# GpSimd's expert steps as loops, with the row indices copied into a small ring

## The chip, the cores and the metric

One core of a Trainium2 chip runs the whole kernel in one launch. The metric is the device time of one execution in microseconds (us), as the median of several runs.

## The reference, cut to what matters

```python
x = x + xattn(layernorm(x), ctx, ctx)      # x, ctx: (64, 128, 256), float32
x = x + moe(layernorm(x))                  # on the 64 * 128 = 8192 rows

def moe(h):                                # E = 8 experts, K = 2 of them for each row
    logits = h @ router_w.T
    probs  = softmax(top 2 of logits)
    y[e]   = gelu(h @ w1[e].T + b1[e]) @ w2[e].T + b2[e]      # 256 -> 512 -> 256
    return sum over the 2 chosen experts of probs * y[e]
```

The attention scores of a batch entry are 256x256, and their softmax goes over the 64 batch entries. So there are two passes over the scores before the attention itself, and then the experts.

## The kernel before, in words

The kernel has four parts: maximum of the scores, exponentials and their sum (with the transposes of the expert weights beside it), attention with the router, and the experts. The first three end at about 300 us of the span. The change lies in the last part.

**What the expert part does.** Each row of `x` (8192 of them) has been stored to a table in HBM, 514 words a row: the sum so far (256 words from `X2`), the normalised row as two float16 halves (from `XN`), and the two probabilities (from `PR`). There are two rounds, one for each choice of the router. In a round the rows are sorted by expert into blocks of 256 rows, called groups here; there are `GROUPS` = 39 of them in a round and `ALL` = 78 in both. VectorE computes for each group a list of row numbers, in the function `indices`: once before the first round (`indices(0)`, it counts `r_index` to 1) and once inside the first round for the second one (`indices(1)`, from a second list that TensorE adds up after its step 36, `list_tokens(1)`). The list is the tile `index`: four int32 words per partition for each group, two to load by (L519) and two to store by (L526; padding rows have a number out of bounds there, and the DMA leaves them out).

**One step of each engine.** All engines walk through steps 0 to 81. In step i
- GpSimd (POOL) issues the two indirect DMAs that load the rows of group i (L519), and the two that store the rows of group i-4 (L526);
- TensorE (PE) multiplies group i-3 with w1 (L665, 24 matmuls), transposes group i-2 (L676, 8) and multiplies group i-4 with w2 (L688, 24);
- ScalarE applies gelu to group i-3 (L1045) and copies the transposed rows (L1053);
- VectorE splits gelu's result in two float16 halves (L937, L939), adds b2 (L926) and adds the result to the rows (L953), which counts up `x_sum`.

In the first round the rows come from the first table and go to the second one; in the second round they come from the second table and go to the output. `row_buf` has `LANES` = 6 lanes of two tiles, and group g is in lane g % 6.

**What orders GpSimd's steps.** A load into a lane waits until both stores of that lane's last group have landed (`x_out`, L516). A store waits until VectorE has finished the group (`x_sum`, L523). PE's transposes wait for the rows (`x_rows_in`, L671). The second round reads what the first one stored, so in step 43 GpSimd waits for all stores of the first round (L502 to L504). Groups 39 to 42 have been started before that, with their normalised rows from the first table; in steps 43 to 45 their rows are loaded a second time, from the second table (`late_loads`, L505 to L511), and VectorE adds b2 to them only then (L946).

**How the steps are written.** `pipeline` and `expert_steps` (L76) write a body into loops: `expert_steps` writes steps 0 to 5 out, makes a loop of steps 6 to 35 (six at a time), writes out 36 to 47, makes a loop of 48 to 77, and writes out 78 to 81. PE, ScalarE and VectorE use it for the experts. GpSimd's expert steps are a plain Python `for` (L501), so all 82 are written out in its program, with constant counts and constant places in `index`. In a loop `i` is a register, `i + k` is the step, `live` says whether a part of the body is to be written for it, and `is_step` picks one step of the written-out ones. `wait_apart` (L114) waits in two instructions, one with the count and one with the constant 1. `after` waits only where the count is above 0.

Of the kernel before, what the change touches and what calls it, by code (L numbers as in the profile page):

```python
# [27 lines left out]
I32 = mybir.dt.int32  # L28
# [6 lines left out]
BATCH, ROWS, DIM = 64, 128, 256  # L35
# [5 lines left out]
SUB = GROUP // P  # L41
GROUPS = TOKENS // GROUP + EXPERTS - 1
TILES = GROUPS * SUB
ROUNDS = 2
# [4 lines left out]
X2 = 0  # L49
# [7 lines left out]
LANES = 6  # L57
L_TR, L_G1, L_G2 = 2, 3, 4
# [39 lines left out]
def round_of(i, k, lag, rnd):  # L98

    return (i + k - lag) // GROUPS if rnd is None else rnd  # L100


def live(i, k, lag, count):

    return not isinstance(i, int) or 0 <= i + k - lag < count


def after(eng, sem, count):

    if not isinstance(count, int) or count > 0:  # L110
        eng.wait_ge(sem, count)


def wait_apart(eng, sem, count):  # L114


    if not isinstance(count, int):
        eng.lower_val(count)
    eng.wait_ge(sem, 1)
    eng.wait_ge(sem, count)  # L120
# [12 lines left out]
def xattn_ffn(nc, x, ctx, router_w, w1, b1, w2, b2, out):  # L133
    w1_rows = w1.rearrange("e f h -> (e f) h")
    w2_rows = w2.rearrange("e h f -> (e h) f")
    out_rows = out.rearrange("b c l -> (b c) l")
    table = [nc.dram_tensor("rows_first", [TOKENS, ROW], F32, kind="Internal").ap(),
             nc.dram_tensor("rows_second", [TOKENS, ROW], F32, kind="Internal").ap()]
    table_b = table[0].rearrange("(b c) w -> b c w", c=ROWS)

    with ExitStack() as stack:  # L141
# [3 lines left out]
        def sem(name):  # L145
            return stack.enter_context(nc.semaphore(name))

        def sems(name, n):
            return [sem(f"{name}{i}") for i in range(n)]
# [129 lines left out]
        r_index = sem("r_index")  # L279
# [7 lines left out]
        def take(words, rows=P):  # L287
            taken[0] += words
            return slots[0:rows, taken[0] - words:taken[0]]
# [23 lines left out]
        listed = take(4 * TILES)  # L313
        token = take(TILES)
        empty = take(TILES)
        index = take(ROUNDS * GROUPS * 2 * SUB).bitcast(I32)
        past = take(ROUNDS * GROUPS * EXPERTS, 1)
        owner = take(ROUNDS * GROUPS, 1)
        owner_i = take(ROUNDS * GROUPS, 1).bitcast(I32)
        assert taken[0] <= 28 * 2 * ROW  # L320
        b2_all = take(EXPERTS * DIM)
        assert taken[0] <= 28 * 2 * ROW
# [9 lines left out]
        x_rows_in = sems("x_rows_in", LANES)  # L332
        x_late_in = sems("x_late_in", L_G2)
        x_out = sems("x_out", LANES)
        x_tr = sem("x_tr")
        x_xT = sem("x_xT")
        x_hid = sem("x_hid")
# [10 lines left out]
        def is_step(i, k, step):  # L348

            return isinstance(i, int) and i + k == step  # L350

        def is_late(g):

            return isinstance(g, int) and GROUPS <= g < GROUPS + L_G2

        def late_loads(step):

            first = step - L_G2 + (step > GROUPS + L_G2)
            return [g for g in range(first, step - L_G2 + 2) if is_late(g) and step >= GROUPS + L_G2]
# [78 lines left out]
        def _(pool):  # L438
# [59 lines left out]
            for r in range(RING):  # L498
                pool.wait_ge(a_stored[r], 16 * (PAIRS // RING))
            pool.wait_ge(r_index, 1)  # L500
            for i in range(ALL + L_G2):  # L501
                if i == GROUPS + L_G2:  # L502
                    for r in range(LANES):
                        pool.wait_ge(x_out[r], 32 * len(range(r, GROUPS, LANES)))  # L504
                for g in late_loads(i):  # L505
                    r = g % LANES
                    pool.wait_ge(x_rows_in[r], 32 * len(range(r, g + 1, LANES)))
                    pool.wait_ge(x_tr, g + 1)
                    for s in range(SUB):
                        pool.indirect_dma_start(row_buf[r * SUB + s], None, table[1],  # L510
                                                bass.IndirectOffsetOnAxis(ap=index[:, g * 4 + s:g * 4 + s + 1], axis=0)).then_inc(x_late_in[g - GROUPS], 16)  # L511
                if i < ALL:
                    g, r = i, i % LANES
                    if g == GROUPS:
                        pool.wait_ge(r_index, 2)
                    after(pool, x_out[r], g // LANES * 32)  # L516
                    source = table[1] if g >= GROUPS and not is_late(g) else table[0]
                    for s in range(SUB):
                        pool.indirect_dma_start(row_buf[r * SUB + s], None, source,  # L519
                                                bass.IndirectOffsetOnAxis(ap=index[:, g * 4 + s:g * 4 + s + 1], axis=0)).then_inc(x_rows_in[r], 16)  # L520
                if i >= L_G2:
                    g, r = i - L_G2, (i - L_G2) % LANES
                    pool.wait_ge(x_sum, g + 1)  # L523
                    for s in range(SUB):
                        rows = row_buf[r * SUB + s] if g < GROUPS else row_buf[r * SUB + s][:, X2:X2 + DIM]
                        pool.indirect_dma_start(table[1] if g < GROUPS else out_rows, bass.IndirectOffsetOnAxis(ap=index[:, g * 4 + 2 + s:g * 4 + 3 + s], axis=0), rows, None,  # L526
                                                bounds_check=TOKENS - 1, oob_is_err=False).then_inc(x_out[r], 16)
            for r in range(LANES):
                pool.wait_ge(x_out[r], 32 * len(range(r, ALL, LANES)))

# [543 lines left out]
```

## Time and profile before

| | us |
|---|---|
| median of 3 runs | 815.88 |
| lowest and highest run | 812.53, 817.51 |
| the profiled execution, its own time | 812.53 |
| span of the profiled execution | 810.7 |
| busy in it: TensorE | 738.9 |
| busy in it: VectorE | 616.6 |
| busy in it: GpSimd | 538.6 |
| busy in it: ScalarE | 387.1 |

The span goes from the first to the last instruction of the profiled execution; its own time is 1.8 us longer. The profile counts an indirect DMA of GpSimd as busy time of POOL from its start until it has been issued, not until its data has landed. PE is TensorE, PEld its weight loads, DVE VectorE, ACT ScalarE, POOL GpSimd, SP SyncE; a q behind the name is the engine's own queue, where register operations, branches and separate waits stand. L519 is line 519 of the kernel. "issue" is idle time in which the engine waited for nothing that the profile shows.

### The profile page before, as it was taken

The page shows a single profiled execution, that of the slowest core. Times are in us where ns is not written, and L with a number is a line of the kernel's source. Part 1 is how long each engine was busy: PE and PEld are TensorE (multiplying, and loading weights), DVE is VectorE, ACT ScalarE, POOL GpSimd, SP SyncE. Part 2 cuts the span into 40 slices and gives each one's busy share as a digit, 9 for nine tenths or more (in the row PEclk, how much of TensorE's full clock was granted, in tenths as well). Part 3 has the DMA queues.
Part 4 walks back from the last instruction along what each step waited for, and adds up shares of the span by engine and source line. Part 5 has one row for each costly group of instructions (what it writes and reads, how often), then busy time and mean ns, then how long its engine had stood idle before and what let it go on. Part 6 is the DMA issues. An engine that isn't in the chain of part 4 may idle for free. (4 is left out here: it accounts for less than half of the span.)

```text
span 810.7 us, 22177 instructions
## 1 busy us (share of the span) xinstructions
PE 738.9 (91%) x5931; PEld 645.2 (80%) x5932; DVE 616.6 (76%) x1520; ACT 387.1 (48%) x716; POOL 538.6 (66%) x658
## 2 busy tenths in 40 slices
PE   6999999599999845599999999999979999999995
PEld 4777888487788735499999999999958999999994
DVE  5998999899999966786676767637467676767664
ACT  3554666366677660245444444514434444444541
POOL 4664777687888720667777777727677777777764
PEclk9999999799999955699999999979999999999998
DMA  7887776257888650445655565535354545454430
GB/s 220 253 261 237 243 236 209 78 170 247 271 266 270 231 183 0 131 142 161 183 168 180 168 186 173 163 92 156 102 167 138 152 142 136 126 146 129 137 113 1
DMA packets 82201, 137.20 MB, mean 169 GB/s; under 512 B 10075, under 2 KB 55140, under 8 KB 82032
## 3 DMA queue, kind: packets, MB, share of 16 engines
q0 software_dynamic: 23104, 68.43, 28.3%
q1 hardware_dynamic: 59056, 68.26, 27.1%
q8 instruction: 22, 0.36, 0.2%
q14 instruction: 19, 0.16, 0.1%
HBM read 94.56 MB, written 47.59 MB: 175 GB/s over the span
## 5 line engine op out<-in xcount | busy, mean ns | idle before, releaser
L1045 ACT ACTIVATE work<-psum,b1T 128x256 f32<-128x256 f32 x312 | 131.0, 471 | 258.4 <-PE psum L665 258.2
L665 PE MATMUL psum<-work,w1T_high 128*128 128x256 f16 x1248 | 212.2, 275 | 2.8 <-ACT work L1053 2.8
L688 PE MATMUL psum<-w2T_high,slots 128*128 x1248 | 210.2, 274 | 1.0 <-issue 0.8
L665 PE MATMUL psum<-work,w1T_low 128*128 128x256 f16 x624 | 171.7, 275 | 0.0
L688 PE MATMUL psum<-w2T_low,slots 128*128 x624 | 170.9, 274 | 0.0
L937 DVE CAST slots<-work 128x512 f16<-128x512 f32 x156 | 68.6, 439 | 117.4 <-ACT work L1045 117.2
L665 PEld LDWEIGHTS psum<-work,w1T_high 128*128 x1248 | 123.2, 99 | 18.6 <-issue 3.3
L688 PEld LDWEIGHTS psum<-w2T_high,slots 128*128 128x128 f16 x1248 | 119.1, 98 | 14.7 <-issue 1.8
L546 PE MATMUL psum<-slots,work 128*128 (+1 forms) x512 | 124.0, 393 | 7.0 <-ACT slots L976 6.4
L519 POOL DMA_INDIRECT slots<-rows_first,slots x86 | 89.2, 1038 | 60.5 <-DVE slots L898 34.6
L526 POOL DMA_INDIRECT rows_second<-slots x78 | 83.5, 1070 | 54.8 <-issue 34.6
L546 PEld LDWEIGHTS psum<-slots,work 128*128 128x128 f32 x512 | 94.4, 193 | 31.8 <-issue 15.3
L939 DVE TENSOR_TENSOR slots<-work,slots 128x512 f16<-128x512 f32 x156 | 108.5, 696 | 5.4
L526 POOL DMA_INDIRECT out_x<-slots x78 | 82.2, 1054 | 42.5 <-issue 32.5
L1053 ACT ACTIVATE work<-psum 128x1024 f16<-128x1024 f16 x78 | 79.9, 1025 | 33.1 <-PE psum L676 33.1
L926 DVE SCALAR_TENSOR_TENSOR slots<-slots 128x256 f32<-128x256 f32 x156 | 68.8, 482 | 28.2 <-issue 13.9
L519 POOL DMA_INDIRECT slots<-rows_second,slots x70 | 69.6, 994 | 21.3 <-issue 21.0
L953 DVE SCALAR_TENSOR_TENSOR slots<-psum,slots 128x256 f32<-128x256 f32 x156 | 68.2, 478 | 3.6 <-PE psum L688 3.2
L618 PE MATMUL psum<-slots,work 128*128 (+1 forms) x256 | 66.0, 402 | 4.4 <-DVE slots L817 4.3
L665 PEld LDWEIGHTS psum<-work,w1T_low 128*128 x624 | 61.7, 99 | 7.7
L688 PEld LDWEIGHTS psum<-w2T_low,slots 128*128 128x128 f16 x624 | 61.3, 98 | 7.4
L478 POOL TENSOR_TENSOR smax<-slots,smax 128x768 f32<-128x768 f32 x31 | 52.3, 1687 | 19.1 <-ACT slots L983 17.7
(124 smaller groups left out, 1081.3 us busy)
## 6 DMA issues: line engine op xcount, KB each, us to landing
work<-in_ctx SPq DMA_DIRECT2D x96, 256.0 KB, 3.4
rows_first<-slots SPq DMA_DIRECT2D x32, 514.0 KB, 3.9
slots<-in_x SPq DMA_DIRECT2D x32, 256.0 KB, 3.9
work<-in_L_ffn_w SPq DMA_DIRECT2D x32, 256.0 KB, 3.2
work<-in_x SPq DMA_DIRECT2D x32, 256.0 KB, 3.2
slots<-rows_first,slots POOLq DMA_INDIRECT x86
rows_second<-slots POOLq DMA_INDIRECT x78
slots<-rows_second,slots POOLq DMA_INDIRECT x78, 3.7
```

The lines of the kernel that those rows point to most:

```text
L519: pool.indirect_dma_start(row_buf[r * SUB + s], None, source, bass.IndirectOffsetOnAxis(ap=index[:, g * 4 + s:g * 4 + s + 1], axis=0)).the ...
L526: pool.indirect_dma_start(table[1] if g < GROUPS else out_rows, bass.IndirectOffsetOnAxis(ap=index[:, g * 4 + 2 + s:g * 4 + 3 + s], axis=0 ...
L546: mm = pe.matmul(psum[:, r2, h * DIM:(h + 1) * DIM], ctx_ring[:, place, h * P:(h + 1) * P], slot(b, 0, DIM), start=True, stop=True)
L618: mm = pe.matmul(psum[:, 2 + r, j * DIM:(j + 1) * DIM], a_ctxT[:, 2 * r + j, h * P:(h + 1) * P], slot(m * 2 + j, h * DIM, DIM), start=(h = ...
L665: mm = pe.matmul(h, w1T[pw][:, f, c, bass.ds(e * P, P)], xT[r2][:, (px * HC + c) * GROUP:(px * HC + c + 1) * GROUP], start=(c == 0 and px ...
L688: mm = pe.matmul(y, act16[r2][pa][:, f * GROUP + s * P:f * GROUP + (s + 1) * P], w2T[pw][:, f, bass.ds(e * DIM, DIM)], start=(f == 0 and p ...
L926: last = dve.scalar_tensor_tensor(rows[:, X2:X2 + DIM], b2_all[:, bass.ds(e * DIM, DIM)], rows[:, PR + now:PR + now + 1], rows[:, X2:X2 + ...
L937: dve.tensor_copy(act16[r2][0][:, cols], act32[r2][:, cols]).then_inc(x_high, 1)
L939: dve.tensor_tensor(act16[r2][1][:, cols], act32[r2][:, cols], act16[r2][0][:, cols], ALU.subtract).then_inc(x_low, 1)
L953: last = dve.scalar_tensor_tensor(rows[:, X2:X2 + DIM], psum[:, 6 + r2, s * DIM:(s + 1) * DIM], rows[:, PR + now:PR + now + 1], rows[:, X2 ...
L1045: last = act.activation(act32[r2][:, f * GROUP:(f + 1) * GROUP], psum[:, 2 + 2 * r2 + f // 2, (f % 2) * GROUP:(f % 2 + 1) * GROUP], ACT.Ge ...
L1053: act.activation(xT[r2], psum[:, 0, :].bitcast(F16), ACT.Copy).then_inc(x_xT, 1)
```

## The change

GpSimd's expert steps go through `expert_steps` as the other engines' do: loops over steps 6 to 35 and 48 to 77, the rest written out. The DMAs of a loop's body take their indices from a fixed place, so at the end of each step GpSimd copies the next group's four words per partition from `index` into `ring_idx`, in the place of that group's lane (`indices_of`, one `tensor_copy` of 128x4 int32, it counts up `x_idx`). The next step's loads wait for it with `wait_apart(pool, x_idx, g + 1)`. The wait for the lane's stores (`x_out`) moves from in front of the loads to in front of this copy, at the end of the step before; so does the wait for the second list (`r_index` 2). The wait for `x_sum` becomes a `wait_apart`. The stores and the late loads read `ring_idx` too. `index` grows by one group, which the last copy reads and nothing uses, and `ring_idx` takes 24 words per partition, so that what is allocated after it in `slots` starts 28 words further on.

```diff
--- before.py
+++ after.py
@@ -313,10 +313,11 @@
         listed = take(4 * TILES)
         token = take(TILES)
         empty = take(TILES)
-        index = take(ROUNDS * GROUPS * 2 * SUB).bitcast(I32)
+        index = take((ROUNDS * GROUPS + 1) * 2 * SUB).bitcast(I32)
         past = take(ROUNDS * GROUPS * EXPERTS, 1)
         owner = take(ROUNDS * GROUPS, 1)
         owner_i = take(ROUNDS * GROUPS, 1).bitcast(I32)
+        ring_idx = take(LANES * 2 * SUB).bitcast(I32)
         assert taken[0] <= 28 * 2 * ROW
         b2_all = take(EXPERTS * DIM)
         assert taken[0] <= 28 * 2 * ROW
@@ -332,6 +333,7 @@
         x_rows_in = sems("x_rows_in", LANES)
         x_late_in = sems("x_late_in", L_G2)
         x_out = sems("x_out", LANES)
+        x_idx = sem("x_idx")
         x_tr = sem("x_tr")
         x_xT = sem("x_xT")
         x_hid = sem("x_hid")
@@ -498,33 +500,48 @@
             for r in range(RING):
                 pool.wait_ge(a_stored[r], 16 * (PAIRS // RING))
             pool.wait_ge(r_index, 1)
-            for i in range(ALL + L_G2):
-                if i == GROUPS + L_G2:
+
+            def indices_of(g, r):
+
+                pool.tensor_copy(ring_idx[:, r * 4:r * 4 + 4], index[:, bass.ds(g * 4, 4)]).then_inc(x_idx, 1)
+
+            indices_of(0, 0)
+
+            def group(i, k, n, rnd):
+                if is_step(i, k, GROUPS + L_G2):
                     for r in range(LANES):
                         pool.wait_ge(x_out[r], 32 * len(range(r, GROUPS, LANES)))
-                for g in late_loads(i):
-                    r = g % LANES
-                    pool.wait_ge(x_rows_in[r], 32 * len(range(r, g + 1, LANES)))
-                    pool.wait_ge(x_tr, g + 1)
-                    for s in range(SUB):
-                        pool.indirect_dma_start(row_buf[r * SUB + s], None, table[1],
-                                                bass.IndirectOffsetOnAxis(ap=index[:, g * 4 + s:g * 4 + s + 1], axis=0)).then_inc(x_late_in[g - GROUPS], 16)
-                if i < ALL:
-                    g, r = i, i % LANES
-                    if g == GROUPS:
-                        pool.wait_ge(r_index, 2)
-                    after(pool, x_out[r], g // LANES * 32)
-                    source = table[1] if g >= GROUPS and not is_late(g) else table[0]
+                if isinstance(i, int):
+
+                    for g in late_loads(i + k):
+                        r = g % LANES
+                        pool.wait_ge(x_rows_in[r], 32 * len(range(r, g + 1, LANES)))
+                        pool.wait_ge(x_tr, g + 1)
+                        for s in range(SUB):
+                            pool.indirect_dma_start(row_buf[r * SUB + s], None, table[1],
+                                                    bass.IndirectOffsetOnAxis(ap=ring_idx[:, r * 4 + s:r * 4 + s + 1], axis=0)).then_inc(x_late_in[g - GROUPS], 16)
+                if live(i, k, 0, ALL):
+                    g, r = i + k, k % LANES
+                    source = table[1] if round_of(i, k, 0, rnd) == 1 and not is_late(g) else table[0]
+                    wait_apart(pool, x_idx, g + 1)
                     for s in range(SUB):
                         pool.indirect_dma_start(row_buf[r * SUB + s], None, source,
-                                                bass.IndirectOffsetOnAxis(ap=index[:, g * 4 + s:g * 4 + s + 1], axis=0)).then_inc(x_rows_in[r], 16)
-                if i >= L_G2:
-                    g, r = i - L_G2, (i - L_G2) % LANES
-                    pool.wait_ge(x_sum, g + 1)
+                                                bass.IndirectOffsetOnAxis(ap=ring_idx[:, r * 4 + s:r * 4 + s + 1], axis=0)).then_inc(x_rows_in[r], 16)
+                if live(i, k, L_G2, ALL):
+                    g, r = i + k - L_G2, (k - L_G2) % LANES
+                    first = round_of(i, k, L_G2, rnd) == 0
+                    wait_apart(pool, x_sum, g + 1)
                     for s in range(SUB):
-                        rows = row_buf[r * SUB + s] if g < GROUPS else row_buf[r * SUB + s][:, X2:X2 + DIM]
-                        pool.indirect_dma_start(table[1] if g < GROUPS else out_rows, bass.IndirectOffsetOnAxis(ap=index[:, g * 4 + 2 + s:g * 4 + 3 + s], axis=0), rows, None,
+                        rows = row_buf[r * SUB + s] if first else row_buf[r * SUB + s][:, X2:X2 + DIM]
+                        pool.indirect_dma_start(table[1] if first else out_rows, bass.IndirectOffsetOnAxis(ap=ring_idx[:, r * 4 + 2 + s:r * 4 + 3 + s], axis=0), rows, None,
                                                 bounds_check=TOKENS - 1, oob_is_err=False).then_inc(x_out[r], 16)
+                if live(i, k, -1, ALL):
+
+                    if is_step(i, k, GROUPS - 1):
+                        pool.wait_ge(r_index, 2)
+                    after(pool, x_out[(k + 1) % LANES], n * 32 + (k + 1) // LANES * 32)
+                    indices_of(i + k + 1, (k + 1) % LANES)
+            expert_steps(pool, group)
             for r in range(LANES):
                 pool.wait_ge(x_out[r], 32 * len(range(r, ALL, LANES)))
```

## Rows read from the trace of the kernel before

**Rows 1.** The page: busy time by engine, and the chain that ended last by engine
```profile
PE 738.9 (91%) x5931; PEld 645.2 (80%) x5932; DVE 616.6 (76%) x1520; ACT 387.1 (48%) x716; POOL 538.6 (66%) x658
...
PE 24%; DMA 2%; issue 1%; DVE 1%; POOL 0%; DVEq 0%; POOLq 0%
```

**Rows 2.** Windows: per window busy time (x instructions) by engine, PE's granted clock, DMA share, GB/s
```profile
100.00:200.00 100.00, 89.22 (x490) 75.34 (x489) 95.42 (x218) 60.69 (x100) 74.36 (x76) 0.93 0.60 187
...
400.00:500.00 100.00, 100.00 (x988) 90.43 (x986) 69.73 (x142) 45.85 (x88) 72.35 (x72) 1.00 0.56 176
...
700.00:780.00 80.00, 80.00 (x793) 72.39 (x792) 55.45 (x114) 36.38 (x71) 57.94 (x57) 1.00 0.47 134
```

**Rows 3.** Chain of waits, second round: start, duration, what
```profile
614.88 0.45 PE psum L676 x8
...
620.57 0.45 PE psum L676 x8
```

**Rows 4.** Groups by line, expert stage: POOL's DMAs, busy, mean ns, idle before
```profile
L526 POOL DMA_INDIRECT out_x<-slots x78 | 82.2, 1054 | 42.5 <-issue 32.5 <-DVE slots L953 10.0
...
L519 POOL DMA_INDIRECT slots<-rows_second,slots x70 | 69.6, 994 | 21.3 <-issue 21.0 <-DVE slots L953 0.3
```

**Rows 5.** Timeline of POOL, second round, behind: start, duration, what, idle before
```profile
627.16 1.01 POOL L526 DMA_INDIRECT out_x<-slots  x1 [0.30 <-issue]
...
632.37 1.02 POOL L526 DMA_INDIRECT out_x<-slots  x1 [0.30 <-issue]
...
637.62 1.02 POOL L526 DMA_INDIRECT out_x<-slots  x1 [0.30 <-issue]
```

**Rows 6.** Timeline of all engines, one step of the second round
```profile
652.24 0.87 DVE L953 SCALAR_TENSOR_TENSOR slots<-psum,slots 128x256 f32<-128x256 f32 x2
...
652.39 0.98 POOL L519 DMA_INDIRECT slots<-rows_second,slots  x1 [0.30 <-issue]
...
653.97 1.01 POOL L526 DMA_INDIRECT out_x<-slots  x1 [0.60 <-issue]
...
660.21 0.61 PE L676 MATMUL psum<-ident,slots 128*128 128x128 f16 x8
```

**Rows 7.** One line, L510 (late loads): issue to landing
```profile
DMA to landing us min/median/max: 3.4/3.7/4.2
```

**Rows 8.** By line, POOL and its queue: duration min/median/max ns, first and last start
```profile
L454 POOL TENSOR_SCALAR minus<-mv x64: 217/218/561, 6.1 to 282.1; 128x2 f32<-128x2 f32 x64
...
L120 POOLq EVENT_SEMAPHORE  x64: 17/17/17, 5.7 to 281.3; - x64
...
L68 POOLq COMPARE_BRANCH  x20: 40/45/58, 23.6 to 277.3; - x20
```

**Rows 9.** Timeline of POOL, attention stage
```profile
240.65 0.56 POOL L454 TENSOR_SCALAR minus<-mv 128x2 f32<-128x2 f32 x1
241.28 0.71 POOL L456 TENSOR_TENSOR rstd<-veps,neg_half 128x2 f32<-128x2 f32 x1
```

**Rows 10.** Timeline of VectorE and POOL, first index list
```profile
324.46 0.24 DVE L898 SCALAR_TENSOR_TENSOR slots<-slots 128x78 int32<-128x78 f32 x1
...
325.71 1.41 POOL L519 DMA_INDIRECT slots<-rows_first,slots  x1 [34.60 <-DVE slots L898]
```

**Rows 11.** Chain of waits, change of rounds
```profile
580.31 0.04 POOLq L508
...
581.12 0.33 POOL slots L510
```

**Rows 12.** Timeline of POOL, change of rounds: stores and a load
```profile
548.11 1.02 POOL L526 DMA_INDIRECT rows_second<-slots  x1 [12.86 <-DVE slots L953]
...
554.53 1.02 POOL L526 DMA_INDIRECT rows_second<-slots  x1 [1.17 <-DVE slots L953]
...
576.79 1.01 POOL L526 DMA_INDIRECT rows_second<-slots  x1 [0.70 <-issue]
...
609.86 0.97 POOL L519 DMA_INDIRECT slots<-rows_second,slots  x1 [0.30 <-issue]
```

## The prediction

> **What bounds the kernel now.** I read the page first, then the stage by windows, then the waits, then GpSimd's timeline. On the page PE is busy 91% of the span and carries most of the chain that ended last; GpSimd (POOL) stands at 0% of that chain [rows 1]. The change touches only the expert stage (326 us to the end). By windows PE is busy for all of it there, at full clock [rows 2], and the chain goes from one group's transposes to the next's in 620.57 - 614.88 = 5.69 us [rows 3]. So the stage costs 5.69 us for each of the 78 groups as long as rows arrive in time. Who must keep up is POOL: it starts four indirect DMAs in each step, and these take 2 x 1.054 for the two stores and 2 x 0.994 for the two loads [rows 4], with 0.30 idle ahead of each: 4.10 + 1.20 = 5.30. Where POOL is behind and runs without a wait, two steps measure 5.21 and 5.25 [rows 5]. POOL thus has only 0.39 us to spare in a step of 5.69. The other number to carry is how early rows land: group 54's second load starts at 652.39, a load lands 3.7 after its start, so 656.1, and PE transposes that group at 660.21 [rows 6, 7]: 4.1 us early.
>
> **Removed.** The written-out list of 320 indirect DMAs with their waits. Nothing in the rows shows it to cost: between DMAs POOL idles 0.30 whether the list is new or not, and the same 0.30 stands inside steps all along [rows 5]. Gain 0, bounded by 0 and 1 us.
>
> **Loops.** The two loops add a branch each 6 steps. GpSimd's other loops show it at 0.045 [rows 8]; 10 passes, and partly beside running DMAs: 0 to 1 us, taken as 0. The loads' and stores' order and their waits for x_out and x_sum are where they were (x_out is now waited for at the end of the step before, directly after the same stores).
>
> **Added: one copy and one wait in each step.** After its two stores POOL copies four indices per partition, and the next load waits until that copy has counted up x_idx. Three pieces are not in the trace of this stage, and each is bounded by near rows.
> - The gap ahead of the copy: one small GpSimd operation follows another after 0.07 even when it waits for it (241.28 - 240.65 - 0.56) [rows 9]. I take 0.08; ends 0.07 and 0.30, the gap ahead of a DMA.
> - The copy: 128x2 operations last 0.217 alone and up to 0.561 beside a busy VectorE [rows 8]. I take 0.25.
> - From the count to the start of the load. `wait_apart` makes two waits; one of them is an instruction of its own, which the trace shows for the norm steps as 64 EVENT_SEMAPHOREs on GpSimd's queue [rows 8]. An instruction of its own stops the queue, so that the DMA behind it is prepared only afterwards. Two places show the price: the index list is ready at 324.70 and the first load starts at 325.71 (1.01); the waits for landed stores end at 580.31 and the late load starts at 581.12 (0.81) [rows 10, 11]. The store behind x_sum agrees: VectorE's pair of L953 ends at 653.11, the store starts at 653.97 (0.86) [rows 6]. I take 0.90.
>
> The load used to start 0.30 after the store; it now starts 0.08 + 0.25 + 0.90 = 1.23 after it. A step of POOL grows by 0.93 to 5.30 + 0.93 = 6.23. That is above 5.69, so POOL becomes the bound and PE waits for rows, d = 0.54 us a step once the early landing is used up. Queued behind the new wait on POOL are both loads and then both stores; PE waits for the loads, and nobody for the stores until the second round begins.
>
> **The sum**, for d = 0.54:
> - Start: the first load comes a copy later (0.35), and groups 1 to 3 come later by up to 2, PE being slow there anyway: 1.0.
> - First round: the rows of group 5 land 1.05 + 0.30 + 1.05 + 0.33 + 0.90 + 1.30 + 3.7 = 8.6 after the first store starts, and are due 6.24 (653.97 to 660.21) + 5.69 = 11.9 after it: 3.3 early. By group 34, the last before the second token list (some 13 us of PE's work in which POOL catches up), PE is late by 29 x 0.54 - 3.3 = 12.4.
> - After the list POOL's last stores of the round came at 548.11, 554.53 and, four steps on, 576.79 [rows 12]. The first step (6.42) hides a step of 6.23; the next four cost 4 x 6.23 = 24.9 in place of 22.3: 2.7. PE does not wait, but the second round begins only when these stores have landed.
> - Round change: two copies stand between the late loads, which the chain follows: 2 x 0.33 = 0.7. Their x_idx wait costs nothing, the late loads run in front of it.
> - Second round: group 46's rows land at 609.86 + 3.7 = 613.6 and are due at 614.88, 1.3 early [rows 3, 12]. A third copy and the wait (0.33 + 0.60) leave 0.4, and 31 further loads take 31 x 0.54 - 0.4 = 16.3.
> Together 1.0 + 12.4 + 2.7 + 0.7 + 16.3 = 33.1 us. Against the profiled execution (span 810.7, time 812.5) this is 845.6; that execution was the fastest of three whose median is 815.9, and on that median it is **849 us**.
> The ends: 5.21 + 0.07 + 0.22 + 0.81 - 0.30 = 6.01 makes d 0.32 and the sum 6.0 + 1.8 + 9.5 + 1.7 = 19, so 835. The dear end, 5.30 + 0.10 + 0.56 + 1.01 - 0.30 = 6.67, makes d 0.98 and 25.1 + 4.4 + 30.0 + 1.7 = 61, so 877.
>
> **Rivals.**
> 1. *The wait is hidden (not slower).* If POOL's queue prepares the load while the copy runs, the load starts 0.30 after the copy as after any instruction, and the step is 5.30 + 0.33 = 5.63, under 5.69. PE never waits; the start and the round change cost about 2: 818. For it: small operations that wait for the one before start after 0.07 [rows 9], so a count made by POOL itself is seen at once. Against it: the three measured releases of a DMA at 0.81 to 1.01 [rows 6, 10, 11], and that the wait is an instruction of its own [rows 8]. The point from which it decides is an added 0.39 us a step. Chance 0.10.
> The Trainium skill (Perfetto Trace Analysis, DMA Instruction — SWDGE (GPSIMD)) says that such a DMA is pushed into a wait queue and waits there while the sequencer goes on. By that rule the sum would be this rival's 818; rows 10 and 11 speak against it for a wait that stands ahead of the DMA.
> 2. *PE loses its clock as well.* PE would be busy 5.69 of 6.23, 91%. A window of the first stage with 89% has a clock of 0.93, against 1.00 with 100% [rows 2]. Were 7% of the 66 bound steps at half clock, each would cost a further 11.4 - 6.2 = 5.2: 66 x 0.07 x 5.2 = 24 more, 873. Against it: the waits are short (0.5) and evenly spaced. With it stands a dear copy (VectorE in the way, 0.56), which gives the same size. Chance 0.10.
> 3. *Faster*, because the short program saves loading: no idle time of POOL is put down to that, and PE has none to give back [rows 2]. 812 at best. Chance 0.02.
> The forecast has 0.78.
>
> **How the numbers follow.** A measurement of this kernel can tell about 1% (8 us) from no change. Forecast and rival 2 are slower by over 1% (0.88); rival 1 is within 1% (0.10); faster 0.02. The range goes from 831 (a little below the cheap end, still without rival 1) to 873 (rival 2's middle, near the dear end).
>
> **What the profile after would show.** Right: a copy of 128x4 on POOL 78 times at 0.2 to 0.4 us; loads starting about 0.9 after it; POOL's step 6.1 to 6.4 in both rounds with no wait for x_sum; PE idle ahead of its transposes, put down to the loads' DMA, 25 to 35 us in all; windows 400:500 and 700:780 with PE at 91%. Wrong: a load 0.3 after the copy and PE at 100% (rival 1); a granted clock under 1.00 in these windows (rival 2); a gap ahead of the copy far over 0.08, or idle time at each sixth step (the loop's branch), which would be terms that I set to nearly nothing.

## The result, and the profile after

| | before | after |
|---|---|---|
| median, us | 816.66 (4 runs) | 853.89 (4 runs: 850.11 to 856.7) |
| span of the profiled execution | 810.7 | 849.2 |

The ratio is 1.0465, with a 95% interval of 1.0418 to 1.0511; the medians lie 37.2 us apart. The forecast was 849 in a range of 831 to 873. I read the profile after in the order in which the prediction names its signs: page, windows, POOL's steps, waits, and then where PE fell behind.

The page: busy time by engine, and the chain that ended last, by engine and by line.
```profile
PE 751.6 (89%) x5931; PEld 642.1 (76%) x5932; DVE 622.8 (73%) x1520; ACT 388.0 (46%) x716; POOL 565.4 (67%) x737
...
issue 12%; POOL 12%; PE 3%; DMA 1%; POOLq 1%; DVE 0%; DVEq 0%; ACT 0%; ACTq 0%
```
The chain now runs over POOL and its issue time, 12% each, where before PE carried it [rows 1]. POOL has 79 instructions more, one copy for each group and one for the group that nothing uses. POOL's busy share hardly moves (66% to 67%): a share over the whole span does not show the new bound.

Windows of the expert stage, columns as in [rows 2].
```profile
400.00:500.00 100.00, 93.42 (x890) 80.80 (x891) 63.73 (x127) 41.15 (x79) 70.88 (x79) 1.00 0.50 158
700.00:780.00 80.00, 74.45 (x706) 63.71 (x704) 49.87 (x100) 33.14 (x65) 56.81 (x64) 1.00 0.42 122
```
PE is no longer busy throughout. Read its count beside its share: 890 matmuls in place of 988 is 90%, and 706 in place of 793 is 89%, while the busy share says 93%: the profile models the ends of matmuls, and short pauses vanish in them. Over the whole span the same 5931 matmuls are busy for 751.6 where they were for 738.9. The granted clock is 1.00 in both windows.

Timeline of POOL, a step and what follows it (start, duration, what, idle before).
```profile
405.61 0.21 POOL L506 COPY slots<-slots 128x4 int32 x1
406.91 1.00 POOL L528 DMA_INDIRECT slots<-rows_first,slots  x1 [1.08 <-issue]
...
409.50 1.06 POOL L536 DMA_INDIRECT rows_second<-slots  x1 [0.30 <-issue]
...
411.85 0.21 POOL L506 COPY slots<-slots 128x4 int32 x1
412.89 1.28 POOL L528 DMA_INDIRECT slots<-rows_first,slots  x1 [0.84 <-POOL slots L506]
```
In these steps POOL does not wait for VectorE any more: the store follows the load after 0.30, where before it stood 0.60 behind [rows 6]. The only idle time besides the 0.30 gaps is the one between copy and load: 0.84, and 1.08 in each third step (411.85 - 405.61 = 6.24 is one step; from store to store the mean of steps 5 to 36 is 6.29, of steps 48 to 77 6.30). The separate wait of the second step shown stands on POOL's queue directly behind the copy, which ends at 412.06 (view of line 120, window 412.0:412.3; a separate wait is an EVENT_SEMAPHORE):
```profile
L120 POOLq EVENT_SEMAPHORE  x1: 17/17/17, 412.1 to 412.1; - x1
```
The load starts 0.8 behind that wait.

POOL's groups by line in the expert stage: busy, mean ns, idle before.
```profile
L528 POOL DMA_INDIRECT slots<-rows_first,slots x85 | 92.3, 1085 | 51.1 <-issue 25.9 <-POOL slots L506 24.9 <-DVE slots L970 0.3
...
L528 POOL DMA_INDIRECT slots<-rows_second,slots x70 | 74.3, 1061 | 40.9 <-issue 21.2 <-POOL slots L506 19.7
L506 POOL COPY slots<-slots 128x4 int32 (+1 forms) x78 | 24.5, 314 | 0.0
```
The copy's line has no idle time ahead of it at all, and the loads have 51.1 + 40.9 = 92 us; the 70 loads of the second round had 21.3 before and have 40.9 now [rows 4]. The view of line 506 says who waited for the copy:
```profile
L506 POOL COPY slots<-slots x79: 186/288/2229, 323.5 to 828.5; 128x4 int32 x60, 128x4 int32<-128x4 int32 x19
...
  POOL slots L528: 68.2, 75
```
PE's waits ahead of its transposes in the expert stage, after and then before (windows 326:849 and 326:811; engine, line, releaser: us in total, times, longest):
```profile
PE psum L693 <- DMA slots<-rows_first,slots: 12.6, 8, 9.1
...
PE psum L693 <- DMA slots<-rows_second,slots: 12.4, 9, 6.1
```
```profile
PE psum L676 <- DMA slots<-rows_first,slots: 8.9, 1, 8.9
...
PE psum L676 <- DMA slots<-rows_second,slots: 5.4, 3, 2.7
```
So 25.0 us of PE's idle time are put down to the loads' DMA, but 14.3 of them were there before: 10.7 are new. A further 12.7 are the longer busy time of the same matmuls over the whole span (751.6 - 738.9). Idle time alone understates the loss; the starts of the transposes date it.

**Where PE fell behind.** Every group has one start of its eight transposes, so their starts, side by side, date the loss. Timeline of PE, groups 10, 34, 42, 43, 45, 46 and 77, after:
```profile
387.00 0.62 PE L693 MATMUL psum<-ident,slots 128*128 128x128 f16 x8
539.35 0.62 PE L693 MATMUL psum<-ident,slots 128*128 128x128 f16 x8 [0.18 <-DMA slots<-rows_first,slots]
597.80 0.61 PE L693 MATMUL psum<-ident,slots 128*128 128x128 f16 x8
609.74 1.04 PE L693 MATMUL psum<-ident,slots 128*128 128x128 f16 x8 [6.08 <-DMA slots<-rows_second,slots]
627.72 0.45 PE L693 MATMUL psum<-ident,slots 128*128 128x128 f16 x5 [2.77 <-DMA slots<-rows_second,slots]
635.50 0.61 PE L693 MATMUL psum<-ident,slots 128*128 128x128 f16 x8
829.36 0.61 PE L693 MATMUL psum<-ident,slots 128*128 128x128 f16 x8
```
The same groups before:
```profile
388.33 0.61 PE L676 MATMUL psum<-ident,slots 128*128 128x128 f16 x8
524.81 0.61 PE L676 MATMUL psum<-ident,slots 128*128 128x128 f16 x8
582.86 0.61 PE L676 MATMUL psum<-ident,slots 128*128 128x128 f16 x8
591.40 0.62 PE L676 MATMUL psum<-ident,slots 128*128 128x128 f16 x8 [2.69 <-DMA slots<-rows_second,slots]
608.56 0.45 PE L676 MATMUL psum<-ident,slots 128*128 128x128 f16 x5 [1.98 <-DMA slots<-rows_second,slots]
614.72 0.61 PE L676 MATMUL psum<-ident,slots 128*128 128x128 f16 x8
791.00 0.61 PE L676 MATMUL psum<-ident,slots 128*128 128x128 f16 x8
```
In the profiled execution after, the stages in front of the experts ended 1.4 us earlier (list ready at 323.29, not 324.70), so 1.4 is added to each difference:

| group | after - before + 1.4 | what lies since the group above |
|---|---|---|
| 10 | 0.1 | early landing used up; the start cost nothing |
| 34 | 15.9 | first round |
| 42 | 16.3 | 0.4 at the second token list; then POOL catches up |
| 43 | 19.7 | change of rounds, last stores late: 3.4 |
| 45 | 20.6 | change of rounds, late loads: 0.8 |
| 46 | 22.2 | change of rounds, PE at the lower clock: 1.6 |
| 77 | 39.8 | second round: 17.6 |

At group 43 the transposes take 1.04 in place of 0.61, right behind 6.08 of idle time: PE runs at the lower of its two clock levels. Windows at the change of rounds, first after, then before:
```profile
600.00:640.00 40.00, 30.26 (x248) 24.57 (x246) 21.96 (x46) 10.69 (x20) 29.56 (x33) 0.87 0.51 147
```
```profile
590.00:600.00 10.00, 7.70 (x56) 5.83 (x56) 6.28 (x14) 2.14 (x4) 7.87 (x8) 0.83 0.55 163
```
A share of 0.87 in 40 us is 10.4 us at half clock, 0.83 in 10 us is 3.4 (0.17 x 10 x 2). So the kernel before lost speed here too, but less of it, and it waited for rows right behind. After, the last part of the slow stretch falls between groups 45 and 46, where PE waits for no rows: 7.78 from start to start in place of 6.16. At the second token list both kernels have a slow stretch of the same size (before 0.60 in 530:540 and 0.89 in 540:550, after 0.84 and 0.64 in 540:550 and 550:560; 10.2 and 10.4 us at half clock).

### The profile page after: what moved, and what is told of

It reads as the page before. It is cut to its first block and busy times, and to the rows that moved or that the text cites. A ratio compares the mean times of both kernels' runs of the same rounds, so it can differ in the third digit from the quotient of the medians.

```text
span 849.2 us, 22604 instructions
## 1 busy us (share of the span) xinstructions
PE 751.6 (89%) x5931; PEld 642.1 (76%) x5932; DVE 622.8 (73%) x1520; ACT 388.0 (46%) x716; POOL 565.4 (67%) x737
## 5 line engine op out<-in xcount | busy, mean ns | idle before, releaser
L705 PE MATMUL psum<-w2T_high,slots 128*128 x1248 | 212.8, 276 | 15.8 <-issue 9.4
L528 POOL DMA_INDIRECT slots<-rows_first,slots x86 | 93.5, 1087 | 52.1 <-POOL slots L506 25.9
L536 POOL DMA_INDIRECT rows_second<-slots x78 | 79.7, 1022 | 34.3 <-issue 32.0
L528 POOL DMA_INDIRECT slots<-rows_second,slots x70 | 74.3, 1061 | 40.9 <-issue 21.2
L536 POOL DMA_INDIRECT out_x<-slots x78 | 79.3, 1016 | 30.7 <-issue 27.3
L943 DVE SCALAR_TENSOR_TENSOR slots<-slots 128x256 f32<-128x256 f32 x156 | 68.9, 483 | 31.4 <-DMA slots<-rows_second,slots 17.6
L693 PE MATMUL psum<-ident,slots 128*128 128x128 f16 x624 | 48.8, 222 | 25.3 <-DMA slots<-rows_first,slots 12.6
```

The source lines that it names most:

```text
L536: pool.indirect_dma_start(table[1] if first else out_rows, bass.IndirectOffsetOnAxis(ap=ring_idx[:, r * 4 + 2 + s:r * 4 + 3 + s], axis=0), ...
L705: mm = pe.matmul(y, act16[r2][pa][:, f * GROUP + s * P:f * GROUP + (s + 1) * P], w2T[pw][:, f, bass.ds(e * DIM, DIM)], start=(f == 0 and p ...
L943: last = dve.scalar_tensor_tensor(rows[:, X2:X2 + DIM], b2_all[:, bass.ds(e * DIM, DIM)], rows[:, PR + now:PR + now + 1], rows[:, X2:X2 + ...
```

## The experiments

The theory going in: POOL's queue stands at the separate wait until the copy has counted, and prepares the load only afterwards; that and not the loops or the copy makes POOL the bound. Rivals: the loops cost, the copy's own time costs, PE loses its clock. Times are medians, ratios are against runs of the kernel before on the same chip.

**e1_loops_only.** The loops stay; `ring_idx` is filled once, no copy in the steps and no wait for one. The loads of the second round read the first table, and all steps use the first six groups' indices, so most of the rows aren't computed.
```diff
+            pool.tensor_copy(ring_idx[:], index[:, 0:LANES * 4]).then_inc(x_idx, 1)
+            pool.wait_ge(x_idx, 1)
...
-                    wait_apart(pool, x_idx, g + 1)
...
-                    indices_of(i + k + 1, (k + 1) % LANES)
+                        wait_apart(pool, x_out[(k + 1) % LANES], n * 32 + (k + 1) // LANES * 32)
```


> The change's loops, but no copy and no index wait in a step: the ring is filled once with the indices of groups 0 to 5, which every later group uses again, and the second round loads from the first table, so most rows of the output are not computed. My theory (the copy and the wait behind it are the whole loss): POOL's step stays at 5.3 us, under PE's 5.69, PE is busy 100% in the windows 400:500 and 700:780, time as before within 4 us: 813 to 821. Rival (the loops, their branches and register operations, or the moved buffers cost something): POOL idle over 0.3 us ahead of a DMA at each step or each sixth step, time over 825.

Measured: 817.41 us, ratio 1.0032 [1.0010, 1.0054]; POOL's step 5.70 and 5.63. A window of it:
```profile
400.00:500.00 100.00, 100.00 (x985) 90.43 (x983) 68.86 (x141) 44.80 (x88) 71.57 (x71) 1.00 0.55 172
```
PE is busy for all of it again. The loops cost 0.3%, and by the interval 0.5% at most. (POOL's steps are given from store to store, for steps 5 to 36 and 48 to 77.)

**e2_copy_no_wait.** As e1, but every step copies its four words, into a tile that no DMA reads, and no load waits for the copy; a copy waits for the count of the copy one step before. It computes as little as e1.
```diff
-                pool.tensor_copy(ring_idx[:, r * 4:r * 4 + 4], index[:, bass.ds(g * 4, 4)]).then_inc(x_idx, 1)
+                pool.tensor_copy(spare_idx[:, r * 4:r * 4 + 4], index[:, bass.ds(g * 4, 4)]).then_inc(x_idx, 1)
...
-                    wait_apart(pool, x_idx, g + 1)
...
+                    pool.wait_ge(x_idx, i + k + 1)
```


> As e1_loops_only (the same six groups' indices each time, most of the output not computed), but with the copy of four indices in each step, into a spare tile that no DMA reads, and with no DMA that waits for it. My theory: the copy alone adds 0.2 to 0.35 us, POOL's step is 5.5 to 5.65, still under 5.69: 815 to 823, and the load after the copy starts 0.3 us or less after it. Rival (the copy is the dear part, by the port that it shares with VectorE or by what it does to the DMA behind it): a load over 0.6 us after the copy, step over 5.9, time over 832.

Measured: 819.52 us, ratio 1.0068 [1.0045, 1.0090]; step 5.69 and 5.66. Timeline of POOL:
```profile
406.07 0.48 POOL L507 COPY spare_idx<-slots 128x4 int32 x1
406.71 1.01 POOL L529 DMA_INDIRECT slots<-rows_first,slots  x1 [0.16 <-issue]
```
The load now starts 0.16 after a copy that takes even longer, 0.48. The copy with the loops is worth 0.7% of the 4.65%, so it is not the main cost.

**e3_written_out.** The change with its copy and its two-instruction wait, all 82 steps written out.
```diff
-            expert_steps(pool, group)
+            for step in range(ALL + L_G2):
+                group(step // LANES * LANES, step % LANES, step // LANES, None)
```


> The change without its loops: all 82 steps of POOL written out with constant counts, the copy and the two waits (one of them an instruction of its own) in each step, the reference computed. My theory: POOL's step is 6.2 to 6.35 as in the changed kernel, the load starts 0.80 to 1.1 us after the copy, time 848 to 858. Rival (a good part of the loss comes with the loops: registers for counts and places): time under 845 and a step under 6.15.

Measured: 854.51 us, ratio 1.0498 [1.0468, 1.0527]; step 6.30 and 6.25. Who waited for its copy:
```profile
  POOL slots L528: 68.2, 75
```
The same 68.2 us as with the loops. With e1 this frees the loops from both sides.

**e4_one_wait.** As e3, but the wait is carried by the first load itself. The copy and the dependence on it stay.
```diff
-                    wait_apart(pool, x_idx, g + 1)
+                    pool.wait_ge(x_idx, g + 1)
```


> As e3_written_out, but the load waits for the copy with one wait that is part of the DMA instruction, with the whole count, and no wait instruction of its own ahead of it; the reference computed. If the separate wait is what stops POOL's queue, so that the DMA's preparation cannot run beside the copy (my theory): the load starts about 0.3 us after the copy, POOL's step is 5.6 to 5.7, time 815 to 824. Rival (a DMA is prepared only when its own wait is over, whichever instruction carries it): the load starts 0.8 us or more after the copy and the time is that of e3, 848 to 858.

Measured: 817.83 us, ratio 1.0046 [1.0029, 1.0062]; step 5.70 and 5.67. Timeline of POOL:
```profile
409.28 0.48 POOL L506 COPY slots<-slots 128x4 int32<-128x4 int32 x1
410.04 1.00 POOL L528 DMA_INDIRECT slots<-rows_first,slots  x1 [0.27 <-POOL slots L506]
```
The load follows the copy it depends on after 0.27 in place of 0.84 (each third step 0.59 in place of 1.08), and all but 3.7 of some 40 us are gone. Separate waits on POOL's queue in the expert stage:
```profile
L120 POOLq EVENT_SEMAPHORE  x78: 17/17/17, 348.3 to 806.4; - x78
```
In e3 there are 156: the 78 waits for x_idx are gone as instructions of their own, and the 78 for x_sum are left. This one line is nearly the whole effect of the change. The Trainium skill (Perfetto Trace Analysis, DMA Instruction — SWDGE (GPSIMD)) says that such a DMA is pushed into a wait queue and waits for its semaphores there. The trace agrees for a wait that the DMA carries (0.27); with an instruction of its own ahead of the DMA, that instruction is what waits, and the load stands 0.84 behind the copy. The count in e4 comes from GpSimd itself; no run has a DMA that carries a wait for another engine's late count.

**e5_vectore_copies.** Loops and separate wait as in the change, but VectorE makes the copy, behind its addition of a step, so the count is there early.
```diff
-                    after(pool, x_out[(k + 1) % LANES], n * 32 + (k + 1) // LANES * 32)
-                    indices_of(i + k + 1, (k + 1) % LANES)
...
+                dve.tensor_copy(ring_idx[:, r * 4:r * 4 + 4], index[:, bass.ds(g * 4, 4)]).then_inc(x_idx, 1)
...
+                    after(dve, x_out[(k + 1) % LANES], n * 32 + (k + 1) // LANES * 32)
+                    indices_of(i + k + 1, (k + 1) % LANES)
```


> The change as it is (loops, the separate wait on x_idx ahead of the loads), but VectorE makes the per-step copy behind its x_sum, so that POOL makes none. Theory: what costs is POOL's queue standing still between the count and the load; if the count is there a step early, the separate wait is passed at once while the last store still runs, and the load follows that store after 0.3. POOL's step 5.3 to 5.7, PE about 100 of 100 in 400:500, time 814 to 822. Rival (a separate wait instruction costs some 0.6 us wherever it stands, satisfied or not): load 0.8 after the store, POOL's step above 5.8, PE under 97 of 100, time 825 to 845. Second rival (the extra work of VectorE, some 0.1 to 0.2 us a step, makes it late): waits of PE for gelu's halves, time 822 to 830.

Measured: 815.28 us, ratio 1.0004 [0.9989, 1.0019]; step 5.70 and 5.65. Timeline of POOL:
```profile
409.59 1.00 POOL L523 DMA_INDIRECT slots<-rows_first,slots  x1 [0.30 <-issue]
```
The separate wait stands in the queue as in the change (at 407.3, during the step's work), and the load follows its store after 0.30. A separate wait costs nothing when its count is there before the queue comes to it. That corrects the theory: it is not the form of the wait alone, but the form together with a count that comes last.

**e6_copy_between.** The change with the copy (and its x_out wait) moved between a step's loads and its stores.


> The change, but the copy (with its wait for x_out) stands between a step's loads and its stores, so the count is there some 2.6 us before the next load's wait. Theory: the copy's own 0.3 and the preparation of the store behind it remain, the load follows the last store after 0.3. The store waits for x_sum through a separate wait as in the change. POOL's step: 4.18 of DMAs + 3 x 0.30 + copy 0.29 + up to 0.84 for the store behind the copy. If the store's preparation also stands still behind the copy it is 6.2 and the time stays at 850 to 856; if the queue goes past the copy and through the satisfied wait for x_sum at once (nothing is waited for), the load and the store are both prepared in time, the step is 5.7 (bound by PE) and the time is 815 to 826. By my theory the second: what costs is an unsatisfied separate wait, not the copy. A wait for x_out (the stores of two steps back landed 3.7 us after their start) may add up to 0.8 in some steps.

Measured: 816.86 us, ratio 1.0023 [1.0002, 1.0043]; step 5.69 and 5.77. Timeline of POOL:
```profile
405.72 0.98 POOL L528 DMA_INDIRECT slots<-rows_first,slots  x1 [0.30 <-issue]
406.68 0.22 POOL L506 COPY slots<-slots 128x4 int32 x1
407.33 1.01 POOL L542 DMA_INDIRECT rows_second<-slots  x1 [0.43 <-issue]
...
410.10 1.01 POOL L528 DMA_INDIRECT slots<-rows_first,slots  x1 [0.30 <-issue]
```
The same instructions as the change in another order, and 0.2% above the kernel before in place of 4.65%. The load is 0.30 behind the store. The copy, its wait and the loops are all still there.

**e7_two_copies.** The change with a second copy, into a spare tile. Its expectation says "behind each copy"; in the kernel that ran it stands ahead of it, so the first outcome it names could not be tested by it (e10 does that).
```diff
+                pool.tensor_copy(spare_idx[:, r * 4:r * 4 + 4], index[:, bass.ds(g * 4, 4)])
                 pool.tensor_copy(ring_idx[:, r * 4:r * 4 + 4], index[:, bass.ds(g * 4, 4)]).then_inc(x_idx, 1)
```


> The change with a second copy of the same size, into a tile that nothing reads, behind each copy (it computes the same result). Theory: POOL is the bound of the expert stage, and each us in its step costs the sum of some 63 steps. The second copy runs while the queue stands between the first copy's count and the load (0.84), so it hides there if the queue goes on past the copy without waiting for its end: then POOL's step stays 6.3 and the time 852 to 858. If the load is prepared only after the second copy has ended, the step grows by its 0.29 and the time by 0.29 x 63 = 18 us: 870 to 875. I hold the first for likelier (0.6), since in the trace the wait is passed right after the first copy's end and the preparation runs on the queue, not on the engine. Rival that PE is the bound after all and the copy's wait only a symptom: no change with either.

Measured: 862.49 us, ratio 1.0586 [1.0560, 1.0611]; step 6.42 and 6.44. Timeline of POOL:
```profile
405.43 0.29 POOL L507 COPY spare_idx<-slots 128x4 int32 x1
405.67 0.18 POOL L508 COPY slots<-slots 128x4 int32 x1
406.69 1.03 POOL L530 DMA_INDIRECT slots<-rows_first,slots  x1 [0.83 <-POOL slots L508]
```
The second copy starts while the first runs, so the pair takes 0.42 and the step grows by 0.13. Neither of the two times in the expectation came, as both reckoned with a whole 0.29 or nothing. 63 such steps are 8.2 us; the ratios differ by 0.0121, 9.9 us. So a us in POOL's step does cost the sum of all steps: POOL is the bound, and the rival that PE is the bound (no change) fell.

**e10_copy_behind.** The same with the two lines exchanged, which is what e7's expectation meant.


> The change with a second copy of the same size into a tile that nothing reads, this time behind the copy that counts (in e7_two_copies it stands ahead of it, unlike what that run's expectation says). There POOL's step grew by 0.13 (the second copy starts while the first runs) and the time by some 10 us. Theory: the engine takes the second copy while the queue stands between the first copy's count and the load, so it lies in the 0.8 us of preparation: the load again 0.84 behind the first copy's end or a little more (the queue also has to pass the copy on, some 0.05), POOL's step 6.30 to 6.36, time 853 to 858 (ratio 1.046 to 1.053). Rival (the load is prepared only when all in front of it has ended): as e7, step 6.42, ratio 1.056 to 1.061.

Measured: 854.02 us, ratio 1.0462 [1.0427, 1.0497]; step 6.25 and 6.32. Timeline of POOL:
```profile
410.30 0.21 POOL L507 COPY slots<-slots 128x4 int32 x1
410.44 0.20 POOL L508 COPY spare_idx<-slots 128x4 int32 x1
411.60 1.00 POOL L530 DMA_INDIRECT slots<-rows_first,slots  x1 [0.96 <-issue]
```
The load is 1.09 behind the end of the copy that counts (410.51), as in each third step of the change; in the steps between, it is 0.83. The same extra work costs 10 us ahead of the count and nothing behind it: during the gap the engine is free for a copy, so the gap lies with the queue.

**e8_scratch_2048.** The change with half the scratch for descriptors.
```diff
-    nc = bacc.Bacc("TRN2", target_bir_lowering=False, num_devices=1, dynamic_dma_scratch_size=4096)
+    nc = bacc.Bacc("TRN2", target_bir_lowering=False, num_devices=1, dynamic_dma_scratch_size=2048)
```


> The change with the scratch for the descriptors of indirect DMAs at 2048 bytes in place of 4096. In the trace of the change each 12th indirect DMA (each third step) starts 1.08 behind the copy and not 0.84. Theory: that is where the ring of descriptors turns round, so that with half the scratch it comes each 6th DMA: the slow start then stands at two DMAs in three steps, of which every second one is behind the copy or in a store's gap. Expected: extra 0.24 per 6 DMAs in place of per 12, POOL's step +0.08 (6.38), time +4 to +6 us over the change. Rival (the 12 comes from something else, such as the loop's body or the number of queue entries): pattern and time unchanged. Second rival: with half the scratch the DMAs wait for earlier ones to finish (3.7 us to landing), POOL's step above 6.6 and the time above 870.

Measured: 855.83 us, ratio 1.0518 [1.0470, 1.0566]; the interval overlaps the change's, so the time does not tell the expected 4 to 6 us from nothing. The step is 6.37 and 6.38. Timeline of POOL:
```profile
408.50 1.00 POOL L528 DMA_INDIRECT slots<-rows_first,slots  x1 [0.99 <-POOL slots L506]
...
414.75 1.12 POOL L528 DMA_INDIRECT slots<-rows_first,slots  x1 [0.99 <-POOL slots L506]
```
The step grew as expected (+0.08), but not in the expected pattern: every step now has 0.99, where it was 0.84, 0.84, 1.08. So the scratch's size does bear on what a preparation takes, and how stays open.

**e9_late_loads_early.** A try to beat both kernels, on the kernel before: the second loads of groups 41 and 42 go into step 43.
```diff
+                if i == GROUPS + L_G2:
+                    late(GROUPS + 2)
+                    late(GROUPS + 3)
                 if i >= L_G2:
```


> Not the change: the kernel before, with the second loads of groups 41 and 42 (late_loads) issued in step 43, behind the load of group 43 and ahead of the store of group 39, in place of steps 44 and 45. What it computes is the same. It tests the reading that at the change of rounds POOL's chain sets PE's time even in the kernel before: there 16 indirect DMAs stand in line from 581.12 on, and VectorE's b2 for groups 41 and 42 waits for the DMAs at 592.62 and 600.43. Theory: their rows come some 5 and 10 us earlier, the stores of groups 39 and 40 come later by up to 5, and PE is released earlier by 2 to 4 us in all: 811 to 813 where before is 815, ratio 0.995 to 0.998. Rival (the later loads of groups 44 and 45 set PE's time, which come no earlier): ratio 0.999 to 1.001. Second rival: the queue stands at the wait for group 42's transposes while group 39's store would have been free to go, ratio 1.002 or more.

Measured: 815.09 us, ratio 1.0004 [0.9986, 1.0022]. From the chain of waits:
```profile
597.34 3.58 DMA slots<-rows_second,slots
```
My theory fell, and its first rival held: behind the first late loads the chain hangs on group 44's second load (597.34, before 596.55), which comes later now, as four late loads stand ahead of it. What waits in one line is only put in another order.

## Why the prediction came out as it did

**What bounds it, and the loops: right.** POOL became the bound (e7), the loops cost 0.3%, at most 0.5% (e1), and e3 without them is no faster than the change. "Gain 0" for the shorter program held.

**POOL's step: right, 0.06 short.** Forecast 6.23, measured 6.29.

| term | forecast | measured |
|---|---|---|
| four DMAs | 4.10 | 4.18 |
| three gaps | 0.90 | 0.90 |
| gap ahead of the copy | 0.08 | 0.00 |
| copy | 0.25 | 0.31 mean, 0.29 median |
| count to load | 0.90 | 0.84, 0.84, 1.08: mean 0.92 |

The term that mattered, 0.90, was read from rows in which the queue stood still at another place [rows 6, 10, 11], and it was right; e4, e5 and e10 show that its reason was right too. The store in [rows 6] has the same price although the kernel before has no separate wait for x_sum: there the queue stops at a MOVE that stands ahead of the store. View of line 526, window 653.0:653.3, before:
```profile
L526 POOLq MOVE  x1: 29/29/29, 653.1 to 653.1; - x1
```
VectorE ends at 653.11, the store starts at 653.97. In all 78 groups this MOVE starts 0.03 to 0.04 behind VectorE's end. So the price was due here too, with a MOVE waiting ahead of the DMA in place of an EVENT_SEMAPHORE. What I had not seen is how narrow the condition is: the price falls due only while the count is the last thing to come. e5 and e6 keep the wait and pay nothing for it.

**The sum: 33.1 forecast, 37.2 in the medians, 38.5 in the spans.** By the prediction's own terms, from the table of groups:
- Start: 1.0 forecast, 0.1 measured. PE's first groups are slow enough to hide it.
- First round: 12.4 forecast, 15.9 measured at group 34, and 16.3 at group 42. This is the term with the largest miss. The rule with PE late from group 11 on held. POOL's step from step 9 to step 35 was 6.33, so d was 0.64; 29 x 0.64 - 3.3 = 15.3 covers most of it.
- Last stores: 2.7 forecast, 3.4 measured (group 42 to 43).
- Round change: 0.7 forecast, 2.5 measured (group 43 to 46). Up to group 45 it is 0.8, as forecast. The other 1.6 are a term that the prediction does not have: PE at its lower clock between groups 45 and 46. The prediction's "at full clock" holds for the two windows that it names, not for the whole stage.
- Second round, from group 46 on: 16.3 forecast, 17.6 measured. With the step of 6.30, d is 0.61 and 31 x 0.61 = 18.9, so 1.3 of reserve were used up first and not 0.4; where the other 0.9 came from is not shown.

Together 39.8, of which 1.4 came back ahead of the expert stage: 38.4, against 38.5 in the spans. The step was short by 0.10 in the first round and by 0.07 in the second, 29 x 0.10 + 31 x 0.07 = 5.1 us: a step near a bound passes its error on multiplied. The misses of the start and of the reserve went the other way, which is luck.

**PE's share: 91% forecast, 93% by busy time, 90% and 89% by count of matmuls.** The step was right, the sign ill chosen.

**PE's idle time: 25 to 35 us forecast, 25.0 measured, but right in number only.** The prediction meant time that the change adds, and 14.3 of the 25.0 were there before.

**The rivals.** Rival 1 (the wait is hidden, 818, 2 us over before) is near what e4 measures, 817.83 (3.7 us over before by the ratio): its price was about right, and its condition is not met, since the wait is an instruction of its own. The Trainium skill's rule, named there, is about a wait that the DMA carries. Rival 2 (the clock) did not come in the steady windows (1.00), only in a small way at the round change (1.6 us). Rival 3 did not come.

## What to carry to other kernels

- Ahead of a DMA that GpSimd starts, a wait of its own is free while its count is early, and costs the whole preparation when the count comes last: here 0.84 and 1.08 us, against 0.27 and 0.59 with the wait on the DMA (shown for a count that GpSimd makes itself). Put it on the DMA, or put the producer a few instructions earlier: e6 gets the change's loops at a ratio of 1.0023 by moving one copy.
- Work out the spare time of each engine per step before adding to it. POOL was busy 66% of the span and had 0.39 us to spare in 5.69; an addition of 1 us in a step of this engine cost 37 us.
- To find where time went, subtract the starts of one instruction that every step has. To read PE's share near a bound, count its matmuls.

## What the runs showed of the hardware that I had not expected

- Each third step of the change, that is each twelfth indirect DMA, is prepared 0.24 us slower (1.08 in place of 0.84). The kernel before has the same pattern at its stores: for the groups 12 to 32 they start 0.84, 0.84 and 1.09 behind VectorE's end. A slow one (VectorE ends at 409.65):
```profile
410.73 1.02 POOL L526 DMA_INDIRECT rows_second<-slots  x1 [0.87 <-issue]
```
  With 2048 bytes of scratch the pattern is gone, and every load stands 0.99 behind its copy (e8).
- A copy on GpSimd starts with no gap behind an indirect DMA's issue, and 0.04 to 0.09 us before a copy ahead of it has ended (e7: 405.67 against 405.43 + 0.29 = 405.72).
- One copy of 128x4 took 2.23 us, from 327.11 to 329.34. VectorE ran an operation of 128x4992 float16 from 326.53 to 329.29 beside it:
```profile
326.53 2.76 DVE L892 TENSOR_TENSOR slots<-slots 128x4992 f16<-128x4992 f16 x1
327.11 2.23 POOL L506 COPY slots<-slots 128x4 int32<-128x4 int32 x1
```
  It ends 0.05 after VectorE's. The Trainium skill (SBUF — State Buffer, SBUF: two separate sides) calls the port pair of VectorE and GpSimd an exclusive lock, held for the whole instruction, when the VectorE operation has two inputs in SBUF, as this one has, and the GpSimd operation reads SBUF; these two rows agree. At this place it cost nothing.
